# Graph attention on one core: middle blocks of 1024 rows, a ring of 13 mask slots, and a new order of matmul steps

**Trace summary.** The page is one execution under the profiler, slowest core; times in us unless marked ns, Lnnn a source line. Parts: engine busy times, 40 slices in busy tenths (PEclk is TensorE's granted clock), DMA queues, the critical chain, the costliest instruction groups (busy, mean ns, idle before and its releaser), DMA issues.

```text
span 633.1 us, 21010 instructions
## 1 busy us (share of the span) xinstructions
PE 547.1 (86%) x8455; PEld 522.6 (83%) x8455; DVE 565.7 (89%) x932; ACT 537.8 (85%) x943; POOL 13.7 (2%) x22
## 2 busy tenths in 40 slices
PE   4996957999799799989999789979997989997991
PEld 3464857999699799989999789978987989997991
DVE  3679999987989999899989998999989998989883
ACT  1579678988799979997999889997999799979952
POOL 2000000000000000000000000000000000001000
PEclk9998878999999899997999899989999999997996
DMA  8866899694988689678887698769766898402000
GB/s 247 251 167 175 193 240 273 140 210 94 204 204 176 161 200 218 191 175 184 180 184 214 167 195 217 185 159 204 188 174 171 199 215 192 84 11 68 2 3 34
DMA packets 122392, 106.81 MB, mean 169 GB/s; under 512 B 72633, under 2 KB 85433, under 8 KB 122301
## 3 DMA queue, kind: packets, MB, share of 16 engines
q1 hardware_dynamic: 118080, 101.28, 67.3%
q10 hardware_dynamic: 4224, 4.19, 2.0%
HBM read 84.41 MB, written 4.26 MB: 140 GB/s over the span
## 4 chain that ended last, share of the span: by engine, by line
issue 98%; POOL 1%; ACT 0%; POOLq 0%; DVE 0%
POOL own L337 0%; ACT y L526 0%; POOL rstd L344 0%; POOLq L347 0%; POOL own L335 0%; POOL ident L328 0%; POOL ones L331 0%; DVE shift L723 0%; POOLq L344 0%; POOLq L337 0%; POOL wlr L332 0%; POOLq L329 0%; POOL ident L329 0%; POOL half L333 0%; POOLq L340 0%
## 5 line engine op out<-in xcount | busy, mean ns | idle before, releaser
L377 PE MATMUL acc<-store_parts,bits 128*128 128x130 f16 x8192 | 489.8, 224 | 61.1 <-DVE bits L656 40.4
L377 PEld LDWEIGHTS acc<-store_parts,bits 128*128 128x128 fp8e4 x8192 | 484.1, 100 | 67.4 <-issue 67.4
L496 ACT ACTIVATE sgn<-slb,slr 128x512 int8<-128x512 f32 x674 | 428.0, 720 | 4.7 <-ACT y L526 4.7
L656 DVE SCALAR_TENSOR_TENSOR bits<-sgn,mask 128x1024 uint32<-128x1024 uint32 x128 | 156.5, 1223 | 28.7 <-ACT sgn L496 21.9
L642 DVE TENSOR_SCALAR sgn<-slb,nsr 128x512 uint8<-128x512 f32 x286 | 123.6, 482 | 0.0
L662 DVE TENSOR_SCALAR bits<-bits 128x1024 uint32<-128x1024 uint32 x128 | 88.3, 690 | 0.3
L619 DVE TENSOR_SCALAR adj_by<-adj_in 128x2048 uint8<-128x2048 int32 x64 | 78.4, 1225 | 0.5 <-DMA mask<-adj_by 0.5
L511 ACT ACTIVATE scratch<-acc,cn 128x130 f32<-128x130 f32 x128 | 46.0, 362 | 10.8 <-PE acc L377 10.8
L482 ACT ACTIVATE sgn<-slb,slr 128x512 int8<-128x512 f32 x64 | 40.4, 709 | 2.2 <-DVE bits L656 2.2
L520 ACT ACTIVATE y<-y 128x1024 f32<-128x1024 f32 (+2 forms) x9 | 8.7, 962 | 33.5 <-DVE y L692 33.5
L344 POOL TENSOR_TENSOR rstd<-var,half 128x4 f32<-128x4 f32 x8 | 9.7, 1211 | 612.4 <-DVE var L719 612.4
(11 more groups left out here) (70 smaller groups left out, 175.5 us busy)
## 6 DMA issues: line engine op xcount, KB each, us to landing
adj_in<-in_adj SPq DMA_DIRECT2D x128, 512.0 KB, 4.9
slb<-sl_rows SPq DMA_DIRECT2D x32, 256.0 KB, 4.4
bits<-in_x SPq DMA_DIRECT2D x8, 512.0 KB, 8.8
xin<-in_x SPq DMA_DIRECT2D x8, 512.0 KB, 5.2
out<-y ACTq DMA_DIRECT2D x8, 512.0 KB, 4.5
mask<-adj_by SPq DMA_TRANSPOSE x128, 4.7
wts<-in_L_gnn_W SPq DMA_DIRECT2D x1, 256.0 KB, 2.8
y<-in_L_gnn_a_l SPq DMA_DIRECT2D x1, 128.0 KB, 4.0
```

The lines of the kernel that those rows point to most:

```text
L377: last = nc.tensor.matmul(acc[:, bank, col:col + PW], by[i][:, q, b, s, :], parts[:, QB * k + q, b, h, i, :], start=first, stop=final, ski ...
L496: last = nc.scalar.activation(to[:, q, b, :], slb[:, h, :], ACT.Sign, bias=slr[:, QB * k + q, b, H + h:H + h + 1])
L656: nc.vector.scalar_tensor_tensor(out=pairs[k][1], in0=sgn[:, k, :], scalar=FLIP, in1=m, op0=ALU.bitwise_xor, op1=ALU.bitwise_and).then_inc ...
```

**Starting point.**

| | before |
|---|---|
| median of three runs | 634.07 us |
| the profiled execution's own time / its span | 634.91 us / 633.1 us |
| PE, PEld busy | 547.1, 522.6 us |
| DVE, ACT busy | 565.7, 537.8 us |
| POOL busy | 13.7 us |
| mean granted TensorE clock | 0.952 of full speed |
| DMA | 106.81 MB, mean 169 GB/s |

**Task.**

```python
def reference(x, adj, L0_gnn_W, L0_gnn_a_l, L0_gnn_a_r):   # x 4096x256, adj 4096x4096 int32, 4 heads of 64
    mask = adj + eye(n) > 0
    Wh = (x @ W).reshape(n, 4, 64)
    sl = einsum('nhd,hd->nh', Wh, a_l)
    sr = einsum('nhd,hd->nh', Wh, a_r)
    e = leaky_relu(sl[:, :, None] + sr.T[None, :, :], 0.2)
    e = where(mask[:, None, :], e, -inf)
    alpha = nan_to_num(softmax(e, axis=2), nan=0.0)
    out = elu(einsum('nhm,mhd->nhd', alpha, Wh).reshape(n, 256))
    return layernorm(x + out)
```

**Modification.** The blocks are now 512, 1024, 1024, 1024 and 512 rows. In a wide block a unit has eight steps of 512 columns by 1024 rows (still 64 matmuls and 1024 words to a step), with four compares of 1024 rows each. The masks lie in a ring of 13 slots, one slot to a step, refilled slot by slot. One DMA transpose turns a tile where two did. A wide unit has six accumulator banks of a rotation over eight, in the order below. ScalarE scales a wide unit's eight sums in one go after its compares of step 3 of the next unit; before, four scales lay between compares of step 2. The shares of the compares, the places of casts and epilogue, and some buffers' places move; the hardware loops are unrolled.

```diff
-    SHARE = ((6, 6, 6, 5), (6, 6, 6, 5), (6, 6, 6, 5), (6, 5, 6, 5))
-    SHARE_LAST = ((6, 6, 6, 5), (5, 5, 6, 5), (5, 5, 4, 5), (5, 5, 5, 5))
+    ROWS = (BLK, 2 * BLK, 2 * BLK, 2 * BLK, BLK)
+    STEPS = tuple(NQ * r // BLK for r in ROWS)
+    HALVES = tuple(r // BLK for r in ROWS)
+    RING = 13
+    SHARE_FIRST = ((8, 8, 8, 8), (8, 8, 8, 8), (6, 6, 6, 6), (6, 6, 6, 6))
+    SHARE_WIDE = ((3, 3, 3, 3, 3, 4, 3, 3), (4, 4, 3, 4, 3, 3, 3, 3), (3, 4, 4, 3, 3, 3, 3, 3), (3, 3, 3, 3, 3, 3, 3, 3))
+    SHARE_LAST = ((6, 6, 6, 5), (6, 6, 6, 5), (5, 5, 5, 5), (5, 5, 4, 5))
+    SHARES = (SHARE_FIRST, SHARE_WIDE, SHARE_WIDE, SHARE_WIDE, SHARE_LAST)
...
+        def sums(c, h, s, i):
+            if HALVES[c] == 1:
+                return 4 * (h % 2) + 2 * (1 - i) + s // 3, PW * (s % 3)
+            return (6 * (H * (c - 1) + h) + 3 * (1 - i) + s // 3) % 8, PW * (s % 3)
...
+            def turn_mask(n):
+                slot = n // 2
+                sp.wait_ge(bytes_ready, n + 1)
+                if n % 2 == 0 and slot >= RING:
+                    c = max(c for c in range(NC) if SLOT0[c] <= slot - RING)
+                    sp.wait_ge(signs_ready, step(c, H - 1, slot - RING - SLOT0[c]) + 1)
                 sp.sem_inc(mask_free, 1)
-                for g in range(2):
-                    sp.dma_start_transpose(to[:, :, g, :], by[:, g, :]).then_inc(mask_landed[q % 2], 16)
+                to = mask[:, slot % RING, BLK * (n % 2):BLK * (n % 2) + BLK].bitcast(U16).rearrange("p (t n) -> p t n", n=P)
+                sp.dma_start_transpose(to, adj_by[:, n % 2, :].bitcast(U16)).then_inc(mask_landed[n % 2], 16)
...
+            def multiply(c, h, k, i, opened):
+                for s in range(SUB * HALVES[c]):
+                    bank, col = sums(c, h, s, i)
+                    if wide and k == 0 and s == 6:
+                        if i == 1:
+                            pe.wait_ge(d_scaled, H * c + h)
+                        else:
+                            pe.wait_ge(acc_free, H * c + h)
...
+            def wide_unit(c, h):
+                opened = set()
+                minus(c, h, 0, opened)
+                minus(c, h, 1, opened)
+                plus(c, h, 0, opened)
+                plus(c, h, 1, opened)
+                for k in range(2, 6):
+                    minus(c, h, k, opened)
+                    plus(c, h, k, opened)
+                minus(c, h, 6, opened)
+                minus(c, h, 7, opened)
+                plus(c, h, 6, opened)
+                plus(c, h, 7, opened)
...
-            with pe.Fori(1, NB - 1) as c:
+            for c in range(1, NC - 1):
                 for h in range(H):
-                    unit(c, h)
+                    wide_unit(c, h)
...
                 for i in range(mine):
+                    q, b = column(c, k, i)
+                    last = nc.scalar.activation(signs_of(c, h, k, i, I8), sl_cols(c, h), ACT.Sign,
+                                                bias=slr[:, q, b, H + h:H + h + 1])
...
+                if between is not None and not HALVES[c] == HALVES[between[0]] == 1:
+                    for s in range(SUB * HALVES[between[0]]):
+                        scale_d(*between, s)
```

More of the change, by code:

```diff
@@ L156, in wh_bank, with step, mask_slot, column @@
         def wh_bank(q):
[L158 to L163, removed]
+            return (acc[:, 4:6, :] if q % 2 else acc[:, 6:8, :]).rearrange("p b (s e) -> p (b s) e", s=2)
+        def sums(c, h, s, i):
+            if HALVES[c] == 1:
+                return 4 * (h % 2) + 2 * (1 - i) + s // 3, PW * (s % 3)
+            return (6 * (H * (c - 1) + h) + 3 * (1 - i) + s // 3) % 8, PW * (s % 3)
+        def step(c, h, k):
+            return STEP0[c] + STEPS[c] * h + k
+        def mask_slot(c, k):
+            return (SLOT0[c] + k) % RING
+        def column(c, k, i):
+            return (2 * k + i // SUB, i % SUB) if HALVES[c] == 1 else (k, i)
+        def units(c):
+            return 2 * SUB // HALVES[c]
+        def signs_of(c, h, k, i, t):
+            to = sgn[:, step(c, h, k) % NQ, :].bitcast(t).rearrange("p (g b n) -> p g b n", b=SUB, n=GRP)
+            return to[:, 2 * (i // SUB):2 * (i // SUB) + 2, i % SUB] if HALVES[c] == 1 else to[:, :, i]
+        def sl_of(c, h):
+            size = ROWS[c]
+            place = (size * h) % (H * BLK)
+            return slb[:, place:place + size]
+        def sl_cols(c, h):
+            return sl_of(c, h).rearrange("p (g n) -> p g n", n=GRP)
         w_loaded, a_loaded = sem("w_loaded"), sem("a_loaded")
@@ L196, in share @@
         def share(c, h, k):
-            return (SHARE_LAST if isinstance(c, int) and c == NB - 1 else SHARE)[h][k]
+            return SHARES[c][h][k]
         def sums_of(c, h, k, usual, late):
-            if isinstance(c, int) and c == 0:
+            if c == 0:
                 return late.get((h, k))
@@ L239, in load_res, with load_adj @@
-            def load_res(c):
-                src = x.rearrange("(c s p) d -> c p s d", p=P, s=SUB)[c]
+            def load_adj(n):
+                c = max(c for c in range(NC) if 2 * SLOT0[c] <= n)
+                k, half = divmod(n - 2 * SLOT0[c], 2)
+                q, z = (2 * k + half, HALF0[c]) if HALVES[c] == 1 else (k, HALF0[c] + half)
+                if n >= 2:
+                    sp.wait_ge(bytes_ready, n - 1)
+                rows_of = adj[z * BLK:(z + 1) * BLK, q * BLK:(q + 1) * BLK].rearrange("(g p r) m -> g p r m", g=2, r=2)
+                for g in range(2):
+                    sp.dma_start(adj_in[:, n % 2, 2 * g:2 * g + 2], rows_of[g]).then_inc(adj_loaded[n % 2], 16)
@@ new lines, in load_sl, with load_res @@
+            def load_sl(c, h, past=None):
+                if past is not None:
+                    sp.wait_ge(cmp_act, past)
+                    sp.wait_ge(cmp_dve, past)
+                first = HALF0[c] * BLK
+                src = sl_rows[h:h + 1, first:first + ROWS[c]]
+                sp.dma_start(sl_of(c, h), src.to_broadcast([P, ROWS[c]])).then_inc(sl_loaded[h], 16)
+            def load_res(z):
+                if z >= 1:
+                    sp.wait_ge(sum_done, z)
+                src = x.rearrange("(c s p) d -> c p s d", p=P, s=SUB)[z]
@@ L255, in _ @@
             store_rows(0, 0, 1)
-            load_adj(0, 0)
+            load_adj(0)
             sp.wait_ge(rows_stored[0], 16)
             load_sl(0, 0)
-            load_adj(0, 1)
+            load_adj(1)
             for h in range(1, H):
                 load_sl(0, h)
[L262 to L265, removed]
+            for n in range(8):
+                load_adj(n + 2)
+                turn_mask(n)
+                if n == 3:
                     store_rows(1, 1, NB)
@@ L269, in _ @@
             sp.wait_ge(slr_copied, NB)
[L270 to L315, removed]
+            for n in range(8, 24):
+                load_adj(n + 2)
+                if n == 16:
+                    sp.wait_ge(parts_ready, NB)
+                turn_mask(n)
+                if n == 13:
+                    load_sl(1, 0, step(0, 2, 0))
+                if n == 21:
+                    load_sl(1, 1, step(1, 0, 0))
@@ new lines, in _ @@
+            for n in range(24, 40):
+                load_adj(n + 2)
+                turn_mask(n)
+                if n == 26:
+                    load_sl(1, 2, step(1, 1, 0))
+                    load_res(1)
+                if n == 29:
+                    load_sl(1, 3, step(1, 2, 0))
+                if n == 33:
+                    load_sl(2, 0, step(1, 3, 0))
+                if n == 39:
+                    load_sl(2, 1, step(2, 0, 0))
+            for n in range(40, 56):
+                load_adj(n + 2)
+                turn_mask(n)
+                if n == 43:
+                    load_sl(2, 2, step(2, 1, 0))
+                if n == 44:
+                    load_res(2)
+                if n == 47:
+                    load_sl(2, 3, step(2, 2, 0))
+                if n == 49:
+                    load_res(3)
+                if n == 51:
+                    load_sl(3, 0, step(2, 3, 0))
+                if n == 55:
+                    load_sl(3, 1, step(3, 0, 0))
@@ new lines, in _ @@
+            for n in range(56, NT):
+                if n + 2 < NT:
+                    load_adj(n + 2)
+                turn_mask(n)
+                if n == 58:
+                    load_sl(3, 2, step(3, 1, 0))
+                    load_res(4)
+                if n == 60:
+                    load_sl(3, 3, step(3, 2, 0))
+                if n == 62:
+                    load_res(5)
+            for h in (0, 1):
+                load_sl(4, h, step(3, 3, 0))
+            for h in (2, 3):
+                load_sl(4, h, step(4, 0, 0))
@@ L352, in _ @@
         def _(pe):
-            def unit(c, h, between=()):
-                u = H * c + h
+            def multiply(c, h, k, i, opened):
+                by = bits[:, step(c, h, k) % NQ, i].bitcast(F8).rearrange("p (v g b t j) -> p v b g t j", v=2, g=2, b=SUB, t=2)
```

(162 more changed lines are left out.)

215 lines of the change are left out of this document (108 added, 107 removed).

**Estimate beforehand.** No engine alone was the limit: three coupled loads of 115 to 117 us were to give 125 to 128 us per 1024 rows, 7 to 10 us less, three times, about 26 us: 608 us, range 594 to 627.

**Effect.** Run time went down by 4.9%.

The changed kernel took 603.33 us (median of four runs, 602.5 to 603.94) against 634.52 us for the kernel before on the same chip: ratio 0.9507, 95% interval 0.9487 to 0.9527, 31.2 us less. The forecast was 608 us with 594 to 627. The profiled execution took 603.58 us, its span is 601.8 us.

What follows compares the result with a forecast made beforehand.

Steps and rivals of the forecast that it cites:

- The fixed cost of a compare: Compares on ScalarE and VectorE: wide ones 1.09 us on ScalarE, 0.98 start to start; near 0.73 us on VectorE.
- The three loads: Middle blocks, per 1024 rows: ScalarE 116 us, VectorE 115 us and TensorE 117 us were expected to meet.
- TensorE's clock: TensorE in 1024 rows: 2048 matmuls at 57.2 ns, its fastest stretch at full clock, need 117 us.
- The waits between them: Middle blocks: coupled through four slots, the three loads cannot run without waits, so 125 to 128 us for 1024 rows.
- the wait for the unit before's sums: TensorE inside step 0 waits for sums that come at VectorE's step 3; an added tie, given no size alone.
- The rival way: Each of twelve wide units stalls some 4 us; wide blocks 137 to 140 us, kernel 645 us; slower has 0.10.
- The ends: First and last blocks of the kernel: claimed to stay nearly as they are.
- The loops: TensorE's pauses of some 4 us, one in each round of the loop, should go.

**Why the prediction was right, and where its terms were off.**

The prediction said faster, by 26 us, because each of the 96 steps in the middle would cost ScalarE and VectorE less. The time fell by 31.2 us, and the cheaper steps are the largest part of it that the runs show. With the rest of the change kept and only the 1024-wide compares made as pairs of 512, the kernel took 618.5 us at nearly the share of compares that the kernel before had, and 628.6 us with three of four on ScalarE, against 603.3 and 603.1 us with whole compares. So the width is worth 15 us with each form at a share near its own, and 25 us at an equal share. The 15 us may hold a few us too much, since no share was fitted to the narrow compares in wide blocks.

- **The fixed cost of a compare.** It was said that a wide compare on ScalarE would take 1.09 us and start 0.98 us after the one before. The trace has 1.15 us, and in one stretch 24 of them in 25.08 us, which is (25.08 - 1.15) / 23 = 1.04 us from start to start; the narrow ones of the kernel before have 0.61. A pair saves 0.18 us, not 0.24. This term was mis-sized because it took a 1024-wide exponential (1.06 us) for the measure, which has no bias by partition. The Trainium skill, page "ScalarE: Activation LUTs", section "What ACT_TABLE_LOAD costs", gives 280 ns + 0.833 ns an element for an activation with such a bias, with overlaps of some 93 ns. That would be 1133 ns for 1024 elements and 707 for 512, an estimate by that page; the trace agrees within 2% with 1152 and 720, and has overlaps of about 110 ns. On VectorE the estimate was 0.73 us and the trace has 0.747 against 0.483 for a narrow one.

- **The three loads.** They were put at 116 (ScalarE), 115 (VectorE) and 117 us (TensorE) for 1024 rows. Cut at TensorE's work, the three wide blocks have 121.3, 120.5 and 118.9 us on ScalarE, 118.4, 113.4 and 106.3 on VectorE, whose casts end before the last block does, and 118.9, 117.7 and 118.0 on TensorE. VectorE's sum was also wrong in itself: 19 us of wide compares in the place of 35 us of narrow ones takes 126 to 110, not to 115. Of 256 narrow compares the kernel before has 182 on ScalarE and 74 on VectorE, not 184 and 72.

- **TensorE's clock.** The prediction took 117 us for TensorE, by a stretch at full clock, without saying why the whole block should run like that. In the kernel before, the same 2048 matmuls took 121.1 to 122.1 us at a granted clock of 0.96 to 0.97. In the changed one they took 117.7 to 118.9 us at 0.97 to 0.99, 57.5 ns each in the last two wide blocks. That is 10.1 of the 31.0 us that the middle gained. The traces show where most of it comes from: right behind each of TensorE's long idle times (3.6 to 7.0 us) its clock stands lower for a few us, and the kernel before has six of these in the middle, the changed one three. The rows are a stretch behind a pause of 4.02 us in the kernel before, and in the changed one a stretch behind a wait of 3.96 us and one without a wait:

```profile
286.50:293.30 6.80, 6.80 (x74) 6.80 (x75) 6.80 (x11) 6.80 (x14) 0.00 (x0) 0.59 1.08 196
319.80:323.20 3.40, 3.40 (x38) 3.40 (x39) 3.40 (x4) 3.30 (x4) 0.00 (x0) 0.60 0.18 39
340.00:430.00 90.00, 90.00 (x1592) 90.00 (x1590) 83.34 (x112) 88.96 (x107) 5.84 (x2) 1.00 0.67 176
```

  In the last of them a matmul takes 56.5 ns. At that pace the 74 of the first row would need 4.2 us and not 6.8: the pause costs 2.6 us more than it lasts. With the loops written out and nothing else, the busy time stayed at 121.1 to 121.3 us for 2048 matmuls and the clock at 0.96, since waits of up to 4.6 us for VectorE came where the pauses had been. The Trainium skill, "TensorE: Matmul & The Clock Gate", section "Back-to-back issue gap", has N / 2.4 + 2.5 ns for a lone matmul's gap, 56.7 ns at 130 columns, and the trace agrees; its 81 ns for sustained streams of 128 columns is not what this trace shows.

- **The waits between them.** Wide blocks of 125 to 128 us were expected, eight to eleven above the loads, since before loads of 127 had made 135. They took 127.3, 122.1 and 122.4 us, where the kernel before took 136.6, 135.3 and 130.9 for the same rows. In the first, TensorE waits 8.4 us, as forecast. In the other two it waits only 4.4 us, half of what was expected, and this is the term that was mis-sized most. TensorE is the limit there: with 5.8 us of compares taken from ScalarE in the last wide block, the block took 122.3 us as before, and the kernel 603.1.

- **What keeps the waits low.** The prediction named the wait for the unit before's sums as a new cost and passed over the order in which TensorE multiplies U of two steps and then S of two steps at a unit's ends, which holds that cost down. In plain order the kernel took 617.2 us, and TensorE's waits for those sums rose from 16.8 to 30.0 us. The new order puts one more multiply of 32 matmuls between a unit's last matmul and the last banks it must find free, and completes U's sums one multiply sooner. In the kernel before TensorE never waited for sums, so these 13.9 us are no gain over it; they are what the wide units would have cost without the order.

- **The rival way.** The prediction feared a stall of some 4 us in each of the twelve wide units. The stall exists, at 4.0 us, but once in each of the last two wide blocks (7.0 us in the first). The timeline of the changed kernel shows one (start, length, engine, line, tile; a bracket is the idle time before):

```profile
313.95 0.17 DVE L805 TENSOR_SCALAR den<-scratch 128x16 f32<-128x16 f32 x1 [1.41 <-ACT y L633]
...
314.71 1.23 DVE L811 TENSOR_TENSOR y<-scratch,den 128x1024 f32<-128x1024 f32 x1
315.86 1.22 DVE L758 SCALAR_TENSOR_TENSOR bits<-sgn,mask 128x1024 uint32<-128x1024 uint32 x1
...
318.25 1.36 DVE L790 TENSOR_TENSOR scratch<-acc,scratch 128x390 f32<-128x390 f32 x3
...
319.77 20.44 PE L445 MATMUL acc<-store_parts,bits 128*128 128x130 f16 x335 [3.96 <-DVE scratch L790]
```

  The division of the second half of the block before waits on VectorE until ScalarE has normalised the first half (1.41 us) and takes its own time; the sums that free TensorE's banks stand behind it. The same rows come before the stall at 441.82 us. The 7.0 us in the first wide block have no division near them:

```profile
153.81 1.23 DVE L722 TENSOR_SCALAR adj_by<-adj_in 128x2048 uint8<-128x2048 int32 x1 [0.74 <-DMA mask<-adj_by]
...
158.71 1.23 DVE L722 TENSOR_SCALAR adj_by<-adj_in 128x2048 uint8<-128x2048 int32 x1 [0.35 <-DMA mask<-adj_by]
...
167.61 143.99 PE L445 MATMUL acc<-store_parts,bits 128*128 128x130 f16 x2496 [7.03 <-DVE scratch L790]
```

  There VectorE casts in each of the block's first four steps, twice after a wait for a transpose, and the sums come at 166.71 us. That these placements make the stalls is read from the trace; no run moved them.

- **The ends.** It was said that the first and last blocks would stay nearly as they are. By TensorE's work the first part took 3.9 us more and the last 4.2 us less, so it holds in the sum, by luck. The first part has twenty casts on VectorE where sixteen lay (4 x 1.22 = 4.9 us), since a wide block needs its masks sooner, and casts waited there 5.4 us for transposes, where 0.5 us was lost before. That these make it longer is argued, not tested.

- **The loops.** The prediction let TensorE's pauses of some 4 us go. They went: five, one at each turn of the hardware loop. Writing out the loops of the kernel before, and nothing else, took it from 634.9 to 629.2 us: of 19.3 us of pauses 14.9 returned as waits for VectorE.

One transpose per tile instead of two accounts for about 3 us (606.8 us with two). With the compares narrow again, 16 us of the gain were left; the loops (6 us, taken in the kernel before) and the transposes (3 us) make up some 9 of them, and the rest is not assigned. Each of these is measured with the other parts in place, and a load that is taken away only helps down to the next limit. The ring of 13 slots and the lump of eight scales were not tried alone.

**What to carry to other kernels.**

When three engines carry nearly equal loads, halving the number of instructions on the two that pay a fixed cost for each is worth doing as long as the third has slack; here the slack ended at TensorE's 57.5 ns a matmul, and after that shifting work from ScalarE to VectorE gave nothing. Before a wide tile form is costed, take a row of the same operation with the same operands (a bias by partition costs extra), and count what the wider blocks push into the first stage. Cut two traces at the work of the engine that sets the pace: here a cut at VectorE's work made the middle gain 44 us, 13 of which were TensorE's work that had only moved across the cuts. Where TensorE must wait for an accumulator bank, independent matmul work ahead of the wait can be worth as much as the cheaper instructions (13.9 us here, against 15 us for the width).

**What the runs showed that was not expected.**

A pause that no semaphore explains, at each of the five turns of a hardware loop, took 3.6 to 4.2 us of TensorE's time each. Writing the loops out saved 5.8 us in all, though TensorE waited for others elsewhere.

POOL's small power operation (128x4) grew from 1.21 us to 2.23 us on the mean and up to 2.99 us, in the changed kernel and in the one that only has its loops written out (POOL busy 13.7 us before, 22.0 and 23.3). It lies off the path, the profile's spans on POOL are rough, and it was not looked into.
